# Layer 1 of an attention pooling kernel: one 64-column product instead of two in 32-column tiles

**Profiler page.** The page is one execution under the profiler, slowest core; times in us unless marked ns, Lnnn a source line. Parts: engine busy times, 40 slices in busy tenths (PEclk is TensorE's granted clock), DMA queues, the critical chain, the costliest instruction groups (busy, mean ns, idle before and its releaser), DMA issues.

```text
span 207.0 us, 7297 instructions; the slowest of 8 cores (201.2 to 207.0 us)
## 1 busy us (share of the span) xinstructions
PE 169.7 (82%) x3162; PEld 100.5 (49%) x3162; DVE 61.8 (30%) x154; ACT 108.1 (52%) x290; POOL 100.3 (48%) x131
## 2 busy tenths in 40 slices
PE   0699989988959687699769889959799769999552
PEld 0365537454624454447445556625356345747151
DVE  2304242324115040232324350411224424232351
ACT  2147773746526464286645747444384627585510
POOL 3999873565624544376453846552365724300000
PEclk9999999999988999999999999997999999999999
DMA  6899999999999999999999999999999946000000
GB/s 125 266 294 335 323 322 330 329 324 317 313 331 328 316 348 326 328 332 326 336 329 336 344 322 337 344 319 310 326 332 332 329 147 277 11 3 5 0 3 6
DMA packets 8464, 55.19 MB, mean 267 GB/s; under 512 B 1136, under 2 KB 1520, under 8 KB 6384
## 3 DMA queue, kind: packets, MB, share of 16 engines
q1 hardware_dynamic: 8432, 54.73, 81.2%
HBM read 54.59 MB, written 0.13 MB: 264 GB/s over the span
## 4 chain that ended last, share of the span: by engine, by line
PE 71%; DMA 12%; issue 11%; SPq 3%; DVE 1%; ACT 1%
PE bank L396 31%; PE bank L412 12%; DMA xs<-in_xT 12%; PE bank L444 11%; PE bank L417 10%; PE bank L431 5%; SPq L174 1%; ACT t L257 1%; PE bank L457 1%; SPq L183 1%; SPq L188 0%; SPq L180 0%; DVE part_sb L346 0%; DVE attn L357 0%; DVE wr L363 0%
## 5 line engine op out<-in xcount | busy, mean ns | idle before, releaser
L396 PE MATMUL bank<-xs,wx 128*32 128x200 f32 x1536 | 85.7, 350 | 13.4 <-issue 10.3
L233 POOL TENSOR_TENSOR wx<-wx_raw,w_xbc 128x320 f32<-128x320 f32 x63 | 55.9, 887 | 74.0 <-PE bank L396 72.1
L271 ACT ACTIVATE t1m<-bank,bias 128x200 f32<-128x200 f32 x128 | 50.8, 436 | 62.1 <-PE bank L396 62.0
L396 PEld LDWEIGHTS bank<-xs,wx 128*32 128x32 f32 x1536 | 50.3, 114 | 48.6 <-issue 30.4
L222 POOL TENSOR_TENSOR wx_raw<-early_sb 128x320 f32<-128x320 f32 x63 | 46.4, 737 | 2.8 <-DMA early_sb<-in_early 2.8
L257 ACT ACTIVATE t<-bank,bias 128x400 f32<-128x400 f32 x64 | 34.6, 591 | 24.3 <-PE bank L417 24.3
L412 PE MATMUL bank<-t1m,later_sb 64*64 64x400 f32 x256 | 31.6, 536 | 3.5 <-issue 2.2
L444 PE MATMUL bank<-xr,wr 128*16 128x128 f32 x800 | 27.9, 273 | 7.1 <-issue 4.9
L331 DVE SCALAR_TENSOR_TENSOR scored<-bank,shift,valid 128x200 f32<-128x200 f32 x16 | 6.8, 426 | 79.7 <-PE bank L431 79.7
L417 PE MATMUL bank<-t1r,later_sb 64*64 64x400 f32 x256 | 30.5, 519 | 0.0
L274 ACT ACTIVATE t1r<-bank,bias 128x200 f32<-128x200 f32 x64 | 28.0, 437 | 1.6 <-PE bank L396 1.6
(11 more groups left out here) (36 smaller groups left out, 34.5 us busy)
## 6 DMA issues: line engine op xcount, KB each, us to landing
xr<-in_xR SPq DMA_DIRECT2D x16, 1600.0 KB, 25.8
xs<-in_xT SPq DMA_DIRECT2D x31, 800.0 KB, 27.0
valid_i<-in_masks SPq DMA_DIRECT2D x4, 400.0 KB, 24.6
xs<-in_xT SPq DMA_DIRECT2D x2, 400.0 KB, 6.5
early_sb<-in_early SPq DMA_DIRECT2D x1, 289.0 KB, 3.1
out<-out_sb SPq DMA_DIRECT2D x16, 8.0 KB, 2.6
later_sb<-in_later SPq DMA_DIRECT2D x1, 221.0 KB, 7.6
```

Of the source, the lines that this page charges most:

```text
L233: nc.gpsimd.tensor_tensor(wx[:, h % WBUF, :, 0:H1], wx_raw[:, h % 2, :, :], w_xbc[:, :].rearrange("p (a h) -> p a h", a=1).broadcast_to([1 ...
L271: last = nc.scalar.activation(t1m[:, i % 2, m % 2, (m // 2) * L:(m // 2 + 1) * L], z, ACT.Tanh, bias=bias_m[:, 4 * i + m:4 * i + m + 1], s ...
L396: last = nc.tensor.matmul(z1_ps[p % ZBUF][TILE * s:TILE * (s + 1), n * L:(n + 1) * L], wx[:, (2 * i + u // HALF_OCT) % WBUF, u % HALF_OCT, ...
```

**Timings so far.**

| what | before |
|---|---|
| time, median of 2 | 208.36 us (208.34 to 208.39) |
| the profiled execution's own time | 208.79 us |
| its span, slowest core | 207.0 us (cores: 201.2 to 207.0) |
| TensorE matmul busy | 169.7 us (82%), 3162 records |
| TensorE weight load busy | 100.5 us (49%), 3162 records |
| ScalarE busy | 108.1 us (52%) |
| GpSimd busy | 100.3 us (48%) |
| VectorE busy | 61.8 us (30%) |
| moved by DMA | 55.19 MB, mean 267 GB/s |

**Task.**

```python
# per user: queries (128), user_behaviors (200 x 128), masks (200)
q = jnp.broadcast_to(queries[:, None, :], (B, L, twoD))          # L = 200, twoD = 128
feats = jnp.concatenate([q, user_behaviors, q - user_behaviors, q * user_behaviors], axis=-1)
h = jax.nn.sigmoid(jnp.einsum('blf,fh->blh', feats, w1) + b1)    # 80 features
h = jax.nn.sigmoid(jnp.einsum('blh,hk->blk', h, w2) + b2)        # 40 features
scores = jnp.einsum('blk,ko->blo', h, w3) + b3
scores = jnp.where(valid, scores, NEG_LARGE)
attn = jax.nn.softmax(scores, axis=1)                            # over the 200
return jnp.sum(attn * user_behaviors, axis=1)
```

**Change tried.** Features 0 to 63 of a user are one product with 64 weight columns in a 64-column tile, where two products in 32-column tiles stood; the last 16 stay in 32-column tiles. The pairs are now m m, m m, r r. All three pairs are issued at the start of the step, ahead of the score and the pooling, and GpSimd waits for whole octets when it reuses a `wx` buffer.

```diff
--- before.py
+++ after.py
@@ -20,7 +20,7 @@
 TILE = 32
 PIECES = 3
 HALF = 64
-PAIRS = ((("m", 0), ("m", 1)), (("r", 0), ("m", 2)), (("m", 3), ("r", 1)))
+PAIRS = ((("m", 0), ("m", 1)), (("m", 2), ("m", 3)), (("r", 0), ("r", 1)))
 R_USERS = (0, 2, 1, 3)
 
 
@@ -228,8 +228,7 @@
                 pool.wait_ge(wx_mul, h)
                 if h >= WBUF:
 
-                    i, n = divmod(h - WBUF, 2)
-                    pool.wait_ge(z1_mm, len(PAIRS) * i + 2 + n)
+                    pool.wait_ge(z1_mm, len(PAIRS) * ((h - WBUF) // 2 + 1))
                 nc.gpsimd.tensor_tensor(wx[:, h % WBUF, :, 0:H1], wx_raw[:, h % 2, :, :],
                                         w_xbc[:, :].rearrange("p (a h) -> p a h", a=1).broadcast_to([128, HALF_OCT, H1]),
                                         ALU.add).then_inc(wx_ready, 1)
@@ -391,10 +390,11 @@
 
                     pe.wait_ge(t1_done, p - ZBUF + 1)
                 for n, (kind, m) in enumerate(PAIRS[b]):
-                    for s in range(QUADS):
-                        u, piece = (2 * m + s // 2, s % 2) if kind == "m" else (4 * m + R_USERS[s], 2)
-                        last = nc.tensor.matmul(z1_ps[p % ZBUF][TILE * s:TILE * (s + 1), n * L:(n + 1) * L],
-                                                wx[:, (2 * i + u // HALF_OCT) % WBUF, u % HALF_OCT, TILE * piece:TILE * (piece + 1)],
+                    tiles, cols = (2, HALF) if kind == "m" else (QUADS, TILE)
+                    for s in range(tiles):
+                        u, first = (2 * m + s, 0) if kind == "m" else (4 * m + R_USERS[s], HALF)
+                        last = nc.tensor.matmul(z1_ps[p % ZBUF][cols * s:cols * (s + 1), n * L:(n + 1) * L],
+                                                wx[:, (2 * i + u // HALF_OCT) % WBUF, u % HALF_OCT, first:first + cols],
                                                 xs[:, i % XBUF, u, :], start=True, stop=True)
                 last.then_inc(z1_mm, 1)
 
@@ -471,8 +471,8 @@
 
             for i in range(STEPS):
                 if i < OCTS:
-                    first_layer(i, 0)
-                    first_layer(i, 1)
+                    for b in range(len(PAIRS)):
+                        first_layer(i, b)
                 g = group_at(i, SCORE_STEP)
                 if g is not None:
                     score(g)
@@ -485,8 +485,6 @@
                 g = group_at(i, SUM_STEP)
                 if g is not None and g % SUMS == SUMS - 1:
                     add_parts(g // SUMS)
-                if i < OCTS:
-                    first_layer(i, 2)
                 if i == 0:
 
                     pe.wait_ge(in_later, 16)
```

**Forecast.** The prediction took TensorE to bound the kernel where the change acts: 208.4 us, less 11 for shorter "issue" gaps, plus 3 for tile shape changes, gave 200.4 us. It predicted 200.5 us, range 193 to 208.

**Outcome.** Change in run time: -7.6%.

The changed kernel takes 192.62 us (median of 11 runs, 191.2 to 195.4); the kernel before takes 208.36 us (median of 10 runs, 207.31 to 209.51). The ratio is 0.9239, 95% interval 0.9202 to 0.9277. In some executions of a kernel the cores of one die are granted a lower clock and take some per cent longer; the medians count these, the ratios compare the others. 192.62 us is 0.4 us under the low end of the predicted range.

A forecast was written before the change was run, and what follows sets the result against it.

The forecast's parts named there:

- TensorE's pace bounds the kernel, and the tile itself saves nothing: TensorE, 71% of the chain of waits: layer 1 should still take about 2.04 us a step with 64-column tiles.
- Fewer instructions shorten the "issue" gaps, as these are late code: TensorE's instruction queue: 16% fewer instructions, each packet covering some 1.2 us more work, take 11 us off 22 us.
- One more shape change a step costs 3 us: TensorE, switching between 32- and 64-column tiles: 0.1 us times 32 steps, some 3 us added.
- The transfers hold little back: Data transfers: at 320 to 330 GB/s they end near 165 us as now, holding back little of the gain.
- The strongest way to the other side, weight loads of 64 columns that do not hide behind two tiles: TensorE, layer 1: unhidden loads cost 0.03 us on 16 records a step, 15 us in all, giving 213 us; slower 0.10.

**Why the prediction was right in kind and wrong in size.**

**The main cause.** TensorE no longer runs out of code at most borders between its blocks of 256 instructions. The blocks are fetched by DMA; while data transfers ran at some 330 GB/s, the next packet of code started 5.3 us after TensorE had crossed into a block (0.5 us once the transfers were over), and TensorE could go on some 2.3 us after that start, 7.6 us in all. A block before the change is only 9.53 / 396 x 256 = 6.2 us of work, from the 9.53 us and 396 instructions of two steps. So TensorE stood still at most borders, 21.4 to 26.4 us a core. The change takes 64 instructions out of two steps and leaves TensorE's work about the same, so a block is 9.83 / 332 x 256 = 7.6 us of work. That covers its successor's fetch on average (4.6 + 2.3 us on the slowest core) but not at every border: 4.4 to 7.5 us of gaps are left. With the 64-column tile alone, in the old order, the gaps were 0.6 us on nearly every core and the kernel took 0.939 of the time before; with the new order alone they stayed and the time did too (ratio 0.997). With most of the row loads left out of the kernel before, the gaps ended when the transfers dropped to half: on core 1, 12.1 us of them up to 86 us and none after. The count of instructions is not the cause by itself: with 32 instructions a step that do no work added to the changed kernel (waits on a semaphore that was reached long ago), the count was that of before, but a block lasted 8.1 us and the gaps stayed at 1.0 to 4.7 us a core.

**TensorE's pace bounds the kernel, and the tile itself saves nothing: right.** Where nothing was waited for, a pair of steps went from 9.53 to 9.83 us.

**Fewer instructions shorten the "issue" gaps, as these are late code: right, and under-sized; this is the step that failed.** The prediction took 11 us off the 22 us of "issue" on the chain. The gaps fell from 26.4 us (core 2 before, the slowest) to 7.5 us (core 6 after, the slowest), by 18.9. I had let each block cover 1.2 us more and then taken off only half of the total. From the rows, a block's work grows by 7.6 - 6.2 = 1.4 us, while 26.4 us over the 20 borders under traffic is 1.3 us a border: nearly every gap is covered whole. A gap is what the fetch takes beyond the block's work, so a block 1.4 us longer removes up to 1.4 us at every border, and not 16% of anything.

**One term was missing: the clock.** Two gaps of 2.58 and 2.69 us in the kernel before were each followed by 3.4 us at the lower of the two clock levels (1.2 in place of 2.4 GHz). The windows of before, core 2, show it in the column ahead of the DMA share:

```profile
60.00:80.00 20.00, 16.38 (x276) 8.85 (x279) 6.02 (x15) 10.34 (x29) 9.33 (x13) 0.91 1.00 332
140.00:160.00 20.00, 18.54 (x344) 10.63 (x342) 4.97 (x14) 10.62 (x29) 9.28 (x12) 0.93 1.00 324
```

and the same windows of the changed kernel, core 6:

```profile
60.00:80.00 20.00, 17.63 (x302) 10.76 (x296) 6.23 (x16) 11.03 (x30) 11.96 (x16) 1.00 0.99 332
140.00:160.00 20.00, 20.00 (x344) 12.36 (x340) 8.48 (x19) 13.48 (x38) 11.48 (x15) 1.00 1.01 334
```

Two stretches of 3.4 us at half clock cost at most 3.4 us of work on that core. The mean granted clock of the eight cores went from 0.977 to 0.992. The size of a gap does not settle it alone: on core 5 of the kernel before, a gap of 2.71 us had no such stretch behind it.

**One more shape change a step costs 3 us: right in kind, low by nearly 2.** It is 0.30 us in a pair of steps, 0.15 us a change where the prediction had 0.1 (it set 0.83 us against the 0.72 of a block at the end of the run; in dense steps such a block takes 0.67), so 16 pairs lose 4.8 us. With the old order kept, the 64-column tile has 12 shape changes in a pair of steps in place of 6, and a pair takes 10.70 us.

**The transfers hold little back: right.** TensorE's waits for `xs` went from 3.0 to 4.5 us. **The strongest way to the other side, weight loads of 64 columns that do not hide behind two tiles, did not come about:** the 32 records of layer 1 take 2.32 us a step, the dense pace of the tiles alone would be 2.04, and the 0.28 left is no more than the two shape changes around them, at some 0.15 us each.

**The sum, slowest core against slowest core:** gaps -18.9, clock behind gaps -3.4, shapes +4.8, waits for `xs` +1.5 make -16.0 us; the spans went from 207.0 to 189.5, by 17.5. The rest lies at the start: on core 2 of the kernel before the first stretch at full clock on record begins at 16.4 us, and layer 1 of the step at 13.0 us took 3.88 us where it takes 2.24 later; on core 6 of the changed kernel it begins at 11.9 us. That is -1.6 us, and not put down to the change, as it begins between 9.8 and 16.4 us on the cores of the kernel before and between 10.3 and 15.7 on those of the changed one. Smaller waits at the start differ by up to 1.1 us, so that the sum closes within 0.1 us is partly luck.

**What to carry to other kernels.**

When "issue" gaps of 1 to 3 us stand on a busy engine's chain, number its instructions: if the gaps repeat at a fixed remainder of 256 and end when the data transfers end, the engine is waiting for code. Then compare the work in 256 instructions with the time from crossing a border to when the next block can run (5.3 + 2.3 = 7.6 us on average in the kernel before, in saturated traffic; less in the others), and put more work into each instruction, or thin the transfers; once a block lasts longer than its fetch, more of the same gains nothing. Keep products of one tile shape together, as each change of shape cost some 0.15 us here.

**What the runs showed of the hardware that I had not expected.**

- A packet of code starts late while data transfers are saturated: 5.3 us from border to packet at 330 GB/s in the kernel before, 1.5 us at some 175 GB/s with most of its row loads left out, 0.5 us with the transfers over, while the packet itself mostly takes 0.9 to 1.4 us in each case.
- Kernels with quite different TensorE programs line up by the work in a block: 6.2 us of work gives 21.4 to 26.4 us of gaps a core, 7.6 us gives 4.4 to 7.5, 8.1 us (the changed kernel with the added waits) 1.0 to 4.7, and 8.3 us (the tile alone in the old order, 10.70 / 332 x 256) 0.6 to 1.0.
- The granted clock fell to 1.2 GHz for 3.4 us right after the two longest gaps (2.58 and 2.69 us) on core 2 of the kernel before, and not after the shorter ones; on core 5 it did not fall after one of 2.71 us.
- A wait on a semaphore that was reached long ago is not free on TensorE when it stands between weight loads: 32 instructions of two such waits each took 1.37 us, 43 ns an instruction.
